# A three-layer typed graph network on one core: root products moved to tile ends, one-hots made for three triples at once, and VectorE's groups of two layers written out

## The edit

- One-hots of three triples are made by one VectorE instruction, and a whole group (nine triples) ahead. GpSimd's refill of a slot waits for the product that read the slot (`seg_ready`).
- The check whether a group fits its windows (`extra_tiles`, `extra_products`) comes once at the head of a group instead of after each triple.
- VectorE's groups of layers 0 and 1 are written out with constant numbers; layer 2 keeps its loop.
- Root products of layers 1 and 2 are made per tile, as soon as the tile's new features stand (`next_root`); layer 0 keeps its product per group. TensorE loops over tiles and, inside, over a tile's groups.
- Several register loads become one for several registers.

```diff
-AHEAD = 3
+BATCH = 3
+BATCHES = TPG // BATCH
+AHEAD = TPG
...
# GpSimd
                         if n >= TPG:
-                            pool.wait_ge(onehot_ready, n - TPG + 1 + AHEAD)
+                            pool.wait_ge(seg_ready, n - TPG + 1)
...
# TensorE
             def group(layer, g):
                 gg = g + layer * GROUPS
-                more = pe.value_load(meta_row[0:1, ds(g * META + (TPG + 2), 1)], min_val=0, max_val=TILES)
+                _, (more,) = nc.values_load_multi_w_load_instructions(
...
+                extra_products(layer, g, more)
                 for k in range(TPG):
                     n = g * TPG + (layer * TRIPLES + k)
-                    pe.wait_ge(onehot_ready, n + 1)
...
+                    if k % BATCH == 0:
+                        pe.wait_ge(onehot_ready, gg * BATCHES + (k // BATCH + 1))
+                    rows_of(layer, g, k)
                     pe.wait_ge(agg_added, n + 1)
                     pe.sem_inc(pe_mark, 1)
-                    products(seg[k % 3], onehot[:, k % AHEAD, :, :], k).then_inc(seg_ready, 1)
-                    extra_products(layer, k, more)
-                    if k == TPG // 2:
+                    products(seg[k % 3], rows, onehot[:, k // BATCH, :, :], k, k % BATCH).then_inc(seg_ready, 1)
+                    if layer == 0 and k == TPG // 2:
                         turn(gg)
-                    if k == TPG - 2:
+                    if layer == 0 and k == TPG - 2:
...
+            def next_root(layer, done):
+
+                pe.wait_ge(fin_ready, done + 1)
+                pe.wait_ge(acc_set, done + 1)
+                pe.sem_inc(pe_mark, 1)
+                for h in range(KH):
+                    last = nc.tensor.transpose(nextT_ps[:, h, :], new_x[:, h * P:(h + 1) * P], ident[:, :])
+                last.then_inc(nextT_ps_ready, 1)
+                pe.wait_ge(nextT_ready, done + 1)
+                pe.sem_inc(pe_mark, 1)
+                nc.tensor.matmul(next_ps, one_row[:, :], bias_bc[0:1, layer + 1, :], start=True, stop=False)
+                for h in range(KH):
+                    last = nc.tensor.matmul(next_ps, nextT[:, h, :], wroot[:, layer + 1, h, :], start=False, stop=(h == KH - 1))
+                last.then_inc(next_ready, 1)
+
+            for layer in range(L - 1):
+                with pe.Fori(0, TILES) as t:
+                    groups_of(layer, t)
+                    with pe.If(t > 0):
+                        next_root(layer, t + (layer * TILES - 1))
+                    pe.sem_inc(pe_mark, 1)
+                next_root(layer, layer * TILES + TILES - 1)
...
# VectorE
-            def make_onehot(g, k):
+            def make_onehots(g, b):
 
                 return nc.vector.tensor_tensor(
-                    onehot[:, k % AHEAD, :, :], place_ps.unsqueeze(1).to_broadcast([P, CH, P]),
-                    key[:, ds(g * TPG + k, 1), :].rearrange("p o c -> p (o c)").unsqueeze(2).to_broadcast([P, CH, P]),
+                    onehot[:, b, :, :], place_ps.unsqueeze(1).to_broadcast([P, BATCH * CH, P]),
+                    key[:, ds(g * TPG + b * BATCH, BATCH), :].rearrange("p t c -> p (t c)").unsqueeze(2).to_broadcast([P, BATCH * CH, P]),
                     ALU.is_equal)
...
+                extra_tiles(layer, g, first, more)
                 dve.wait_ge(agg_zeroed, gg + 1)
-                dve.sem_inc(dve_mark, 1)
+                held(g)
                 for k in range(TPG):
...
                     nc.vector.tensor_tensor(window, seg[k % 3].rearrange("p h (r w) -> p h r w", r=R), window, ALU.add).then_inc(agg_added, 1)
-                    extra_tiles(layer, g, k, first, more)
-                    make_onehot(g, k + AHEAD).then_inc(onehot_ready, 1)
+                    if k % BATCH == BATCH - 1:
+                        make_onehots(g + 1, k // BATCH).then_inc(onehot_ready, 1)
...
             for layer in range(L - 1):
                 dve.wait_ge(acc_set, layer * TILES + 1)
-                with dve.Fori(0, TILES) as t:
-                    groups_of(layer, t)
+                for g in range(GROUPS):
+                    group(layer, g)
```

More of the change, by code:

```diff
@@ L88, in gnn_ffn @@
         code_x = sb("code_x", [P, CH], fp32)
+        rows_x = sb("rows_x", [P, CH * D], fp32)
         sums_x = sb("sums_x", [P, KH, P], fp32)
@@ L101, in gnn_ffn @@
         new_x = sb("new_x", [P, D], fp32)
+        nextT = sb("nextT", [P, KH, P], fp32)
+        one_row = sb("one_row", [1, P], fp32)
         eps_col = sb("eps_col", [P, 1], fp32)
@@ L151, in gnn_ffn @@
         root_ps = banks[6][:, D:2 * D]
+        nextT_ps = banks[7][:, 0:D].rearrange("p (h n) -> p h n", h=KH)
+        next_ps = banks[7][:, D:2 * D]
         mag_ps = banks[7][:, 0:D].rearrange("p (h n) -> p h n", h=KH)
@@ L216, in gnn_ffn @@
         acc_set = sem("acc_set")
+        nextT_ps_ready = sem("nextT_ps_ready")
+        nextT_ready = sem("nextT_ready")
+        next_ready = sem("next_ready")
         group_done = sem("group_done")
+        rows_landed = sem("rows_landed")
+        rows_x_ready = sem("rows_x_ready")
         code_x_ready = sem("code_x_ready")
@@ L282, in _ @@
             load_weights(0)
+            for l in range(L):
+                sp.dma_start(wroot[:, l, :, :], w_root[ds(l, 1), :, :].rearrange("o (h p) e -> (o p) h e", p=P)).then_inc(root_loaded, 16)
             sp.wait_ge(span_stored, 16)
@@ L295, in _, with load_tile @@
             sp.dma_start(end_row[0:1, 1:TILES + 1], end_dram.rearrange("t o -> (t o)").unsqueeze(0)).then_inc(ends_loaded, 16)
[L297 to L315, removed]
+            sp.wait_ge(first_stored, 16 * XCHUNKS)
+            def load_tile(g, tile):
+                sp.wait_ge(xT_ps_ready, g + 1)
+                sp.sem_inc(sp_mark, 1)
+                sp.dma_start(x_tile[:, :], tables[0][ds(tile * P, P), :]).then_inc(x_tile_loaded, 16)
+            with sp.Fori(0, TILES) as g:
+                load_tile(g, g)
+            with sp.Fori(TILES, GROUPS) as g:
+                load_tile(g, TILES - 1)
+            for layer in range(L - 1):
+                sp.wait_ge(out_ready, (layer + 1) * GROUPS)
+                sp.wait_ge(stored, 16 * TILES * (layer + 1) + 16)
+                load_weights(layer + 1)
             sp.wait_ge(out_stored, 16 * TILES)
@@ L373, in _, with products @@
             pe.reg_mov(extras, 0)
-            def products(to, hot, k):
+            def products(to, of, hot, k=0, hot_k=0):
                 for h in range(KH):
@@ L379, in products, with rows_of @@
                         s = (k * CH + j) * D + h * P
-                        last = nc.tensor.matmul(to[:, h, :], rows[:, s:s + P], hot[:, j, :], start=(j == 0), stop=(j == CH - 1))
+                        last = nc.tensor.matmul(to[:, h, :], of[:, s:s + P], hot[:, hot_k * CH + j, :], start=(j == 0), stop=(j == CH - 1))
                 return last
-            def extra_products(layer, k, more):
+            def rows_of(layer, g, k):
+                gg = g + layer * GROUPS
+                if k < TPG - 1:
+                    pe.wait_ge(gathered[k], gg * (16 * CH) + 16 * CH)
+                else:
+                    with pe.If(g < GROUPS - 1):
+                        pe.wait_ge(gathered[k], g * (16 * CH) + (layer * (GROUPS - 1) * (16 * CH) + 16 * CH))
+                        pe.sem_inc(pe_mark, 1)
@@ L384, in extra_products @@
+            def extra_products(layer, g, more):
                 with pe.If(more > 0):
+                    for k in range(TPG):
+                        rows_of(layer, g, k)
                     pe.wait_ge(rel_loaded, 32 * (layer + 1))
+                    pe.sem_inc(rows_landed, 1)
                     with pe.Fori(0, more):
[L387 to L398, removed]
+                        with pe.Fori(0, TPG):
+                            with pe.Fori(0, R) as r:
+                                done = pe.snap(extras, min_val=0, max_val=1 << 20)
+                                pe.wait_ge(onehot_x_ready, done + 1)
+                                pe.sem_inc(pe_mark, 1)
+                                products(extra_ps, rows_x, onehot_x).then_inc(seg_x_ready, 1)
+                                pe.wait_ge(sums_x_ready, done + 1)
+                                pe.sem_inc(pe_mark, 1)
+                                for h in range(KH):
+                                    last = nc.tensor.matmul(extra_out, sums_x[:, h, :], wrel[:, h, ds(r * D, D)],
+                                                            start=(h == 0), stop=(h == KH - 1))
+                                last.then_inc(out_x_ready, 1)
+                                pe.reg_add(extras, extras, 1)
+                    pe.sem_inc(pe_mark, 1)
@@ L410, in group @@
                 gg = g + layer * GROUPS
-                more = pe.value_load(meta_row[0:1, ds(g * META + (TPG + 2), 1)], min_val=0, max_val=TILES)
+                _, (more,) = nc.values_load_multi_w_load_instructions(
```

(133 more changed lines are left out.)

9 lines of the change are left out of this document (5 added, 4 removed).

## The computation

```python
def gnn(x, edge_index, edge_type, W_rel, W_root, bias):      # x: (6250, 256)
    src, dst = edge_index
    for l in range(3):
        xr = jnp.einsum('nd,rde->rne', x, W_rel[l])           # 8 relations
        agg = segment_sum(xr[edge_type, src], dst, 6250)
        x = relu(agg + x @ W_root[l] + bias[l])
    return x

x = x + gnn(layernorm(x), (src, dst), edge_type, W_rel, W_root, bias)
x = x + ffn(layernorm(x))      # sign(sx @ sw.T) * exp(logsumexp(log|x| + log|w|)) + b, 256 -> 256
```

## Where the time went without the edit

| | |
|---|---|
| median of three runs | 8726.41 us |
| the profiled execution's own time | 8724.12 us |
| its span in the profile | 8722.1 us |
| TensorE matmuls (PE), busy | 5107.8 us, 59% |
| TensorE weight loads (PEld), busy | 4367.7 us, 50% |
| GpSimd (POOL), busy | 4453.3 us, 51% |
| VectorE (DVE), busy | 1908.1 us, 22% |
| ScalarE (ACT), busy | 633.9 us, 7% |
| DMA | 687.22 MB, 79 GB/s over the span |
| mean granted TensorE clock | 0.726 of full speed |

### One profiled run, no edit

How to read it: one execution, slowest core, us unless ns; L and a number is a source line. 1 busy time by engine, 2 the same in 40 slices (tenths; PEclk the granted TensorE clock), 3 DMA queues, 4 the chain that set the end, 5 groups by cost and what they waited for, 6 DMA issues and landing times.

```text
span 8722.1 us, 92212 instructions
## 1 busy us (share of the span) xinstructions
PE 5107.8 (59%) x25952; PEld 4367.7 (50%) x25953; DVE 1908.1 (22%) x4692; ACT 633.9 (7%) x866; POOL 4453.3 (51%) x4715
## 2 busy tenths in 40 slices
PE   4655665665655555565565565555555655555555
PEld 3555555555554555555455555444444444444444
DVE  3112112111211111211211221122222222222222
ACT  2000000000000000000000000000000000000000
POOL 4555555555554555555555555444444444444443
PEclk6777777777777777777777777777776777777777
DMA  5222222222222222222222222222222222222221
GB/s 150 81 79 82 81 80 81 81 81 81 80 81 84 80 79 79 82 81 80 81 81 81 81 81 81 80 72 71 72 72 71 72 71 71 72 71 71 72 71 54
DMA packets 300951, 687.22 MB, mean 79 GB/s; under 512 B 81774, under 2 KB 150717, under 8 KB 300894
## 3 DMA queue, kind: packets, MB, share of 16 engines
q0 software_dynamic: 225072, 614.90, 24.6%
q1 hardware_dynamic: 47012, 45.21, 1.6%
q10 hardware_dynamic: 28810, 26.57, 0.9%
HBM read 660.68 MB, written 25.68 MB: 79 GB/s over the span
## 4 chain that ended last, share of the span: by engine, by line
PE 33%; issue 25%; another core or an unknown queue 23%; DVEq 9%; DVE 8%; ACT 1%; DMA 0%; POOL 0%; SPq 0%; ACTq 0%
PE bank L380 17%; PE bank L441 14%; DVE onehot L732 3%; DVEq L783 2%; PE bank L506 1%; DVE agg L797 1%; DVEq L786 1%; DVEq L787 1%; DVEq L788 1%; DVEq L816 1%; PE bank L433 1%; DVEq L815 1%; PE bank L502 0%; DVEq L818 0%
## 5 line engine op out<-in xcount | busy, mean ns | idle before, releaser
L364 POOL DMA_INDIRECT rows<-node_table,idx x4689 | 4445.9, 948 | 4200.8 <-DVE onehot L732 2764.9
L380 PE MATMUL bank<-onehot,rows 128*128 128x128 f32 x18792 | 3036.1, 317 | 2528.9 <-issue 1602.2
L380 PEld LDWEIGHTS bank<-onehot,rows 128*128 128x128 f32 x18792 | 2788.7, 228 | 2784.4 <-issue 2774.4
L441 PE MATMUL bank<-wrel,agg 128*128 128x256 f32 x5568 | 1624.9, 463 | 513.3 <-issue 510.8
L441 PEld LDWEIGHTS bank<-wrel,agg 128*128 128x128 f32 x5568 | 1316.2, 240 | 823.0 <-issue 579.1
L797 DVE TENSOR_TENSOR agg<-bank,agg 128x256 f32 x1566 | 659.4, 421 | 4691.3 <-remote 2895.2
L732 DVE TENSOR_TENSOR onehot<-bank,key 128x384 f32<-128x384 f32 x1569 | 865.0, 551 | 1.1 <-issue 1.0
L567 ACT COPY agg<-zero_col 128x2304 f32<-128x2304 f32 x174 | 367.3, 2111 | 5805.1 <-PE bank L441 3878.1
L810 DVE SCALAR_TENSOR_TENSOR acc<-bank,in_first,acc 128x256 f32 x174 | 84.2, 484 | 1840.0 <-PE bank L441 1219.0
L433 PE MATMUL bank<-wroot,xT 128*128 128x256 f32 x696 | 279.9, 462 | 208.7 <-issue 204.0
L433 PEld LDWEIGHTS bank<-wroot,xT 128*128 128x128 f32 x696 | 137.0, 212 | 302.5 <-issue 298.1
(11 more groups left out here) (129 smaller groups left out, 631.9 us busy)
## 6 DMA issues: line engine op xcount, KB each, us to landing
rows<-node_table,idx POOLq DMA_INDIRECT x4689
x_tile<-node_table SPq DMA_DIRECT2D x174, 128.0 KB
node_table<-new_x ACTq DMA_DIRECT2D x98, 128.0 KB, 1.7
x_in<-in_x_dram SPq DMA_DIRECT2D x8, 768.0 KB, 10.9
wrel<-in_L_gnn_W_rel_dram SPq DMA_DIRECT2D x6, 1024.0 KB
xres<-in_x_dram ACTq DMA_DIRECT2D x48, 128.0 KB
out_dram<-res ACTq DMA_DIRECT2D x48, 128.0 KB
node_table<-x_in SPq DMA_DIRECT2D x7, 768.0 KB, 8.1
```

The costliest lines, as they stand in the source:

```text
L364: pool.indirect_dma_start(rows[:, s:s + D], None, tables[layer % 2], bass.IndirectOffsetOnAxis(ap=idx[:, g * TPG + k, j:j + 1], axis=0),). ...
L380: last = nc.tensor.matmul(to[:, h, :], rows[:, s:s + P], hot[:, j, :], start=(j == 0), stop=(j == CH - 1))
L441: last = nc.tensor.matmul(out_ps, agg[:, h, r, 0:P], wrel[:, h, r * D:(r + 1) * D], start=(r == 0 and h == 0), stop=(r == R - 1 and h == K ...
```

## Forecast, written ahead of the run

With VectorE's stalls mostly gone, TensorE was to set the pace: 39 us for 116 groups (4,520 us), 45 us for 58 layer-2 groups (2,610 us), plus 130 us of preparation, making 7,260 us, between 6,650 and 7,950.

## On the chip

Run time went down by 3.6%.

The changed kernel takes 8413.98 us (median of eight runs, 8397.98 to 8423.36), against 8726.21 us before: a ratio of 0.964, 95% interval 0.9629 to 0.965. The profiled execution took 8412.4 us.

The account below looks back on a forecast made before the run.

Parts of the forecast that it names:

- that VectorE held up the group by its loop and branches: VectorE before its additions: 2895.2 us of unexplained idle, 17 us a group, blamed on loop and nine branches, mostly removable.
- the root products per tile: TensorE at each tile: some 4 us of root products, counted within the 39 us group.
- its way to a slower end: TensorE's loop remains and root products wait serially for ScalarE, 4 us for 98 tiles, nothing won: 9,100 us; slower 0.04.
- 34 us a group: GpSimd as the floor: a group's 27 gathers at 1.25 us each, without one-hot waits.
- its wait for the one-hot: GpSimd before gathers: 2764.9 us of idle ended with a one-hot, expected to go with one-hots a group ahead.
- TensorE's unexplained idle time before its products: TensorE's 1602.2 us of unexplained idle, 9 us a group, of which half was counted as remaining.
- The pace of 39 us for layers 0 and 1: TensorE sets the group's time in layers 0 and 1: 39 us for 116 groups, 4,520 us.
- in place of 45: Layer 2's group time: 45 us for 58 groups, 2,610 us.
- its 6 us for a tile's tail: Layer 2: the serial tail of each tile adds about 6 us, making 45 us a group.

## Afterwards

### Why the prediction was wrong: right direction, a fifth of the size

The forecast was 7,260 us (6,650 to 7,950) and the kernel takes 8414 us: the change gains 312 us, not 1,470.

**The step that failed: that VectorE held up the group by its loop and branches.** The prediction took the idle time with no releaser before VectorE's additions (2895.2 us, 17 us a group) for that loop, "since the products added there were done", and expected to lose most of it by writing the groups out; 2191.3 us of it stayed. The products were not reported done. TensorE's records show when a product starts, and their ends are modelled; the Trainium skill ("Perfetto Trace Analysis", "Tensor Engine Instruction (MATMUL, LD_WEIGHTS)") says so, and that the signal comes when PSUM has acknowledged the write; no run here shows that acknowledgement itself. In the trace of the kernel before, every one of the 311 waits that make up the 2895.2 us ended 0.3 to 0.4 us after the rise of the products' semaphore (`seg_ready`), and 2755.9 us of them lie between the product's modelled end and that rise. In the changed kernel 568 of 1,566 additions start over 5 us after the modelled end, and in one group of layer 1 VectorE and GpSimd come out of such a wait 0.13 us apart. With the gathers left out after the first nine triples, every rise comes within 0.02 us of the modelled end, and the kernel takes 5518 us. With VectorE's loops put back it takes 8472 us against 8414, so writing them out is worth some 58 us. The rule quoted from the Trainium skill's "Runtime: NRT & Kernel Launch" ("Instruction fetch mechanics"), that a branch out of the fetched window stalls, is not what this idle time was.

**The main cause of the outcome.** While gathers run, TensorE's products are reported late, before the change (380 of the 1,503 signals matched in its trace come over 10 us after the product's modelled end) and after it (316 of 1,507). The sixth addition of a group comes 24 us after the first product in both (layers 0 and 1), so the wait on which the forecast counted stayed. What the change gains is that GpSimd's gathers restart 3.2 us after a group's first product in place of 7.5 to 9.1, because GpSimd waits for the product instead of a one-hot. Put alone into the kernel before, that one wait gave a ratio of 0.902 on a second chip, more than the whole change; there the granted clock rose too, from 0.71 to 0.77.

**The term mis-sized: the root products per tile.** The prediction allowed 4 us of TensorE's time, a term that no row before showed. They cost a gap of 6.6 to 7.1 us between the relation product and the next group's first product: per tile TensorE stands 4.0 us for ScalarE (389.5 us over 98) and computes 2.9 us (99.8 + 186.4 us). ScalarE zeroes `agg` for 2.11 us before it copies the transposed tile that TensorE waits for, and the zeroing itself waits for the relation product, whose signal is late too (1.7 us in the median). GpSimd stands meanwhile. The product is not made as soon as the tile's features stand: it is that of the tile before, whose features were ready 45 us earlier in one group of layer 1 (3017.70 and 3062.97 us). With the tile-end root products left out the kernel takes 7875.5 us, 538 us less. So layers 0 and 1 gained 67 us together, and layer 2, which has no such product, 249 us. The prediction named this wait as its way to a slower end, but at 4 us for 98 tiles, some 390 us.

**What held.** GpSimd's gathers take 34 us a group, under every measured period with gathers, and its wait for the one-hot did go; but 2044.9 us of idle time that a product ends took its place. TensorE's unexplained idle time before its products fell by 43% (1602.2 to 919.1 us), where the prediction took half. The pace of 39 us for layers 0 and 1 was not reached (46.5 us): by the figures above some 3 of the missing 7.5 us are the root product, and the rest lies inside the group, where the late products are. Layer 2 has 50.3 us in place of 45; its 6 us for a tile's tail stood on no row either, and it measures 3.8 us slower than the other layers.

**What stays open.** Which part of a gather holds the products back isn't settled. It is not that both use one tile: with products that read another tile, 561 additions are as late and the kernel takes 8394 us. With half the bytes per row 620 are, in a single run on the second chip. The number of gathers and signals, and GpSimd's own work, went away only together. Nor is it known whether the products run late or are only reported late.

### What to carry to other kernels

Idle time with no releaser behind a TensorE product is not proof that the waiting engine is slow. Look whether a second engine that waits for the same product comes out at the same moment, and take the transfers away once before rewriting the waiting engine's code. Release a gather's buffer on the instruction that read it, and not on a later step of another engine. Before a short product goes in at a stage's end, look at what its copies queue behind on the other engine, since TensorE waits for all of that.

### What the runs showed of the hardware

TensorE's products are reported late while GpSimd's indirect gathers run, though all transfers together move 80 GB/s and the gathers take 25% of the DMA engines' time over the span: the additions of 568 of 1,566 products start over 5 us late with gathers, and none without them. Without gathers their signals rise within 0.02 us of the modelled end. In the changed kernel the signals of VectorE and ScalarE rise some 0.01 us after the instruction's end with the gathers running, so the lateness is TensorE's. It does not depend on whether the product reads the tile being written (561 of 1,566). VectorE's loops over tiles and groups cost only some 58 us over 116 groups, half a us a group.
